# The last batch's sums leave their PSUM banks by ScalarE and are normalised beside the third tile of the self attention

## The chip, the cores and the metric

The kernel runs on one core of one Trainium2 chip. The metric is the device time of one execution in microseconds. Five engines work side by side, each through its own list of instructions, and meet at semaphores: PE (TensorE, the matmuls, with its weight loads listed as PEld), DVE (VectorE), ACT (ScalarE), POOL (GpSimd) and SP (SyncE, which issues most of the DMAs). PE writes its results to eight banks of PSUM; DVE and ACT read them there.

## The reference, cut to what matters

One Perceiver layer over 16 batches of 128 rows and 512 channels, with 2048 context rows for each batch. Three blocks follow each other:

```python
x = x + xattn(layernorm(x), ctx, ctx)        # softmax attention, 16 heads of 32
x = x + self_attn(layernorm(x))              # causal linear attention with relu features, then an MLP
x = x + ffn(layernorm(x))                    # gated, on weights and inputs rounded to 4 bit blocks
# xattn, for each head:  softmax(q k^T / sqrt(32)) v,  then @ wo + bo
```

The change concerns the end of `xattn` and the begin of `self_attn`.

## The kernel before

**The stages.** `attention_phase` goes through the 16 batches one by one, in 16 steps each: scores, exponentials, weighted sums of the values. `self_stage` then goes through 16 tiles, one for each batch: the product with `wo`, the residual, two norms, queries, keys and values, the masked products, the output product and a third norm. `mlp_stage` and `ffn_stage` follow. The order of every engine's work is written out by hand; nothing is planned by a program. `Tile(n, k)` is tile 4n + k; `pipeline` writes the steps for the first four tiles out one by one, then loops over four tiles at a time, then writes out the drain. In step `s` an engine works on tile `s` and on the three tiles ahead of it (`s.back(1)` to `s.back(3)`) at different stages of theirs.

**The last batch.** There is no next batch beside which its sums could be finished. So its weighted sums are collected in PSUM bank 4 and its denominators in bank 5, and the first two tiles of the self attention (`FIRST`, `SECOND`) are worked into its sixteen steps: their product with `wo`, and the first tile's norms. `normalise_last` on DVE takes the reciprocal of bank 5 and multiplies bank 4 by it; `add_bias(LAST)` on POOL adds the value bias; `store(LAST)` on SP writes the result to DRAM, where the last tile's load finds it much later.

**The same banks again.** The self attention numbers its banks in its own way: `bank = [banks[:, k] for k in (0, 7, 6, 2, 3, 4, 5, 1)]`. So `turn_features`, which transposes a tile's query and key features into its banks 5 and 6, writes banks 4 and 5 of PSUM, where the last batch's sums lie. Before the change PE is kept off by the order of DVE's list alone: `turn_features` waits for `phi_q`, and DVE makes that after `normalise_last`.

**The order around it, engine by engine.**

- PE: the last sums (`weigh`, `sum_up`), then `queries`, `keys_values` and `turn_features` of tile 0, then the pipeline from tile 2 on: `turn_input` of tile 1, `query_keys` of tile 0, `input_product` of tile 2, and so on, up to the sums over the masked products of tile 0 (L712, L716), and `turn_features` of tile 1.
- DVE: `turned_lo` of tile 0, `normalise_last`, then `dve_step(Tile(0, 1))`: `input_norm` of tile 1 (it writes `x1`, `u` and `yn`), `phi_q` and `kT` of tile 0. Then `weights_lo` of the fifth weights and the step of tile 2: `input_lo`, `turned_lo` of tile 1, two masks of tile 0, `input_norm` of tile 2, `phi_q` of tile 1, the other two masks.
- POOL: `pool_step(FIRST)`, `add_bias(LAST)`, a wait for five broadcast rows in SBUF, then `pool_step` of tile 1, which begins with `xbo` (`x` plus the output bias); DVE's `x1` needs it.
- ACT: the copy of the turned tile 0 (`yT`), then `relu_k`, `v` and `qT` of tile 0, `weights_hi` of the fifth weights, `input_hi` of tile 2.
- SP: weights 3 and 4 of five, `store(LAST)`, the last two of the five rows (they lie where the queries of the cross attention were), the fifth weights, a wait until the store has landed, then the loads of tile 2 and the pipeline.

Of the kernel before, what the change touches and what calls it, by code (L numbers as in the profile page):

```python
# [5 lines left out]
F32 = mybir.dt.float32  # L6
F32R = mybir.dt.float32r
ACT = mybir.ActivationFunctionType
# [290 lines left out]


def drain(s):

    return s.k if isinstance(s.n, int) and s.n == B // UNROLL else None


def self_stage(nc, sc, banks, att, x, wo, bo, ln1, w_qkv, wo2, ln2, resid, y2, id_t, ones):
# [76 lines left out]

    def sync(sp):
        def step(s):
            if s.exists():
                load_tile(sp, s)
            if drain(s) == 0:
                stage.after.load_first(sp)
            elif drain(s) is not None:  # L390
                stage.after.load_weights(sp, drain(s) + 1)
            e = s.back(4)
            if e.exists():
                sp.wait_ge(r_ready, START + e.count(plus=1))
                sp.dma_start(resid_v[e.n][e.k], r_out[:, e.ring(2)]).then_inc(r_stored[e.ring(2)], 16)
                sp.wait_ge(z_ready, START + e.count(plus=1))
                sp.dma_start(y2_v[e.n][e.k], z_out[:, e.ring(2)]).then_inc(z_stored[e.ring(2)], 16)

        pipeline(nc, sp, step, 4, first=2)
# [13 lines left out]

    def pool_step(pool, s, await_room=None):
        if s.exists():
            pool.wait_ge(x_loaded[s.ring(2)], START + s.back(s.ring(2)).count(8, 16))
            await_count(pool, x1_ready, s.count(plus=-1))
            pool.tensor_tensor(xbo[s.ring(2)][:], x_t[:, s.ring(2)], rows["bo"][:], ALU.add).then_inc(xbo_ready, 1)
            rsqrt(pool, 0, s)
            pool.wait_ge(u_ready, START + s.count(plus=1))  # L420
            pool.tensor_tensor(xu[s.k][:], x1[:], u[s.k][:], ALU.add).then_inc(xu_ready, 1)
            rsqrt(pool, 1, s)
            pool.wait_ge(yn_ready, START + s.count(plus=1))
            pool.tensor_tensor(ys[:], yn[:], rows["s1"][:], ALU.mult).then_inc(ys_ready, 1)
            pool.wait_ge(ys_ready, START + s.count(plus=1))
            await_count(pool, t2, s.count(plus=-1))
            if await_room:
                await_room()
            pool.tensor_tensor(y[:, s.ring(2)], ys[:], rows["b1"][:], ALU.add).then_inc(y_ready, 1)
        e = s.back(3)  # L430
        if e.exists():
            rsqrt(pool, 2, e)
            pool.wait_ge(zn_ready, START + e.count(plus=1))
            pool.tensor_tensor(zs[:], zn[:], rows["s2"][:], ALU.mult).then_inc(zs_ready, 1)
            pool.wait_ge(zs_ready, START + e.count(plus=1))
            await_count(pool, z_stored[e.ring(2)], e.back(e.ring(2)).count(8))
            pool.tensor_tensor(z_out[:, e.ring(2)], zs[:], rows["b2"][:], ALU.add).then_inc(z_ready, 1)

    def gpsimd(pool):
        def step(s):  # L440
            if drain(s) is not None:
                stage.after.weights_lo(pool, drain(s))
            pool_step(pool, s)

        pipeline(nc, pool, step, 3, first=1)
# [7 lines left out]
    def input_hi(act, s):  # L453
        act.wait_ge(att_loaded[s.ring(2)], START + s.back(s.ring(2)).count(8, 16))
        await_count(act, m1, s.count())
        act.activation(attT[0][:], att_t[:, s.ring(2)], ACT.Copy).then_inc(attT_hi, 1)

    def act_step(act, s):
        e = s.back(1)
        if e.exists():  # L460
            act.wait_ge(t2, START + e.count(plus=1))
            act.activation(yT[0][:], bank[1], ACT.Copy).then_inc(yT_hi, 1)
        e = s.back(3)
# [85 lines left out]

    def dve_step(dve, s):  # L550
        e = s.back(1)
        if e.exists() and not (isinstance(e.n, int) and (e.n, e.k) == (0, 0)):
            turned_lo(dve, e)
# [13 lines left out]
        if e.exists():  # L567
            dve.wait_ge(set_up, START + 3)
            mask_products(dve, e, 0)
            mask_products(dve, e, 1)  # L570
        e = s.back(3)
        if e.exists():
# [32 lines left out]

    def vector(dve):
        def step(s):
            if s.exists():
                input_lo(dve, s)
            dve_step(dve, s)  # L610

        dve_step(dve, Tile(0, 1))
        weights_lo(dve, 4)
        pipeline(nc, dve, step, 3, first=2)
# [52 lines left out]

    def tensor(pe):
        def step(s):
# [57 lines left out]
        queries(pe, Tile(0, 0))  # L727
        keys_values(pe, Tile(0, 0))
        turn_features(pe, Tile(0, 0))
        pipeline(nc, pe, step, 3, first=2)  # L730
# [3 lines left out]
    stage.constants, stage.pool_step, stage.rows_loaded = constants, pool_step, rows_loaded  # L734
    stage.weights_hi, stage.input_hi = weights_hi, input_hi
    stage.weights_lo, stage.input_lo, stage.turned_lo = weights_lo, input_lo, turned_lo
# [9 lines left out]
def attention_phase(nc, x, wq, bq, ctx, wk, bk, wv, bv, ident, wo, bo, ln1, w_qkv, wo2, ln2,  # L746
# [23 lines left out]
    with ExitStack() as stack:  # L770
# [5 lines left out]
        pairs = sc.at("x_pairs", [P, HG, 2, S], F32, 81)  # L776
        total = sc.at("x_total", [P, DC, HG, S], F32, 85)
        more_pairs = sc.at("x_more_pairs", [P, HG, 2, S], F32, 101)
        part = sc.at("x_part", [P, HG, S], F32, 93)
# [83 lines left out]
        def _(sp):  # L863
# [12 lines left out]
            def store(i):  # L876
                sp.wait_ge(out_ready, START + (i + 1))
                sp.dma_start(attT[i], out_t[:]).then_inc(stored, 16)

            def macro(i, ahead=True):  # L880
                load_ctx(i + 1, 1)
# [37 lines left out]
            late.load_weights(sp, 3)  # L919
            store(LAST)  # L920
            late.load_last_rows(sp)
            late.load_weights(sp, 4)
            sp.wait_ge(stored, START + 16 * B)
            late.sync(sp)
            late.after.sync(sp)
# [3 lines left out]
        def _(pool):  # L929
# [53 lines left out]
            late.pool_step(pool, FIRST, lambda: pool.wait_ge(scored, START + LAST * NS + (NS - DC + 1)))  # L983
            add_bias(LAST)
            pool.wait_ge(late.rows_loaded, START + 80)
            late.gpsimd(pool)
            late.after.gpsimd(pool)
# [3 lines left out]
        def _(act):  # L991
# [72 lines left out]
            for s in range(NS):  # L1064
# [6 lines left out]
                if s == 7:  # L1071
                    late.input_hi(act, SECOND)
            act.wait_ge(pv_done, START + B * NS)
            late.scalar(act)
            late.after.scalar(act)
# [3 lines left out]
        def _(dve):  # L1079
# [50 lines left out]
            def normalise_last():  # L1130
                dve.wait_ge(den_done, START + B)
                dve.wait_ge(out_ready, START + LAST)
                dve.reciprocal(recip[:], bank[:, 5]).then_inc(recip_ready, 1)
                dve.wait_ge(recip_ready, START + B)
                dve.tensor_tensor(recip[:], bank[:, 4], recip[:], ALU.mult).then_inc(normed, 1)

# [51 lines left out]
            late.turned_lo(dve, FIRST)  # L1188
            normalise_last()
            late.vector(dve)  # L1190
            late.after.vector(dve)
# [3 lines left out]
        def _(pe):  # L1195
# [207 lines left out]
            sum_up(NS - 1)  # L1403
            late.tensor(pe)
            late.after.tensor(pe)
# [884 lines left out]
```

## Time and profile before

| | |
|---|---|
| time, median of 3 runs | 3542.54 us (3541.42 to 3542.59) |
| profiled execution, its own time | 3544.18 us |
| its span, first to last instruction | 3542.4 us |
| mean granted TensorE clock | 0.993 of full speed |
| PE busy | 3448.8 us, 97% of the span |
| DVE, ACT, POOL busy | 1748.1, 1109.2, 2034.7 us |

The profile is that of one execution, and its time stands above the median of the runs; the rows below are on its clock, in microseconds from the start of the span. The self attention begins near 2400. A row in order of time has the start, the duration, the engine, the line of the kernel, the operation with the tiles it writes and reads, the count of instructions merged into it, and in brackets how long the engine stood idle ahead of it and who released it ("issue": it waited for nothing that the profile shows).

### The profile page before, as it was taken

How to read it: one execution, taken by the hardware profiler on the slowest of the kernel's cores; microseconds unless marked ns; L12 is line 12 of the kernel's file. 1: busy time of each engine (PE TensorE's matmuls, PEld its weight loads, DVE VectorE, ACT ScalarE, POOL GpSimd, SP SyncE). 2: the span in 40 equal slices, each digit the busy share in tenths (PEclk: the TensorE clock that was granted, in tenths of full speed). 3: DMA queues.
4: the chain of work that ended last, by engine and by line, in shares of the span. 5: the costliest groups of instructions: out<-in, count | busy, mean ns of one | idle time of the engine just before them, and what ended most of it. 6: DMA issues, size and time to landing. Idle time of an engine off the chain costs nothing.

```text
span 3542.4 us, 77850 instructions
## 1 busy us (share of the span) xinstructions
PE 3448.8 (97%) x32204; PEld 2690.9 (76%) x32204; DVE 1748.1 (49%) x3286; ACT 1109.2 (31%) x1280; POOL 2034.7 (57%) x1174
## 2 busy tenths in 40 slices
PE   7999999999999999999999999998999899989999
PEld 5777777777777777777777777776777788878887
DVE  5323333233332333333323333356888588789997
ACT  2233333333333333333333333351112322321111
POOL 2177877778777777787777877822444500023332
PEclk9999999999999999999999999999999999999999
DMA  3211110110110101111111011021112322410000
GB/s 122 76 40 34 37 34 28 43 42 29 34 46 25 46 28 43 34 37 34 32 39 46 28 43 34 25 76 52 48 53 79 125 98 98 131 65 25 20 22 18
DMA packets 83371, 174.64 MB, mean 49 GB/s; under 512 B 7184, under 2 KB 43152, under 8 KB 73872
## 3 DMA queue, kind: packets, MB, share of 16 engines
q1 hardware_dynamic: 82512, 168.14, 14.1%
q8 instruction: 254, 4.16, 0.5%
q10 hardware_dynamic: 576, 2.10, 0.2%
q14 instruction: 29, 0.24, 0.0%
HBM read 136.39 MB, written 33.82 MB: 48 GB/s over the span
## 4 chain that ended last, share of the span: by engine, by line
PE 87%; DVE 6%; issue 2%; POOL 1%; DMA 1%; ACT 1%; SPq 0%; ACTq 0%; DVEq 0%; POOLq 0%
PE a_bank L92 62%; PE a_bank L1229 7%; PE a_bank L1256 7%; PE a_bank L1244 6%; PE a_bank L1239 2%; DVE s_rden L557 1%; DVE s_am L517 1%; PE a_bank L2206 1%; DVE s_st L104 1%; POOL m_w L1618 0%; DMA m_w_raw<-in_w 0%; PE a_bank L1275 0%; POOL s_rstd L412 0%; ACT x_probsT L1014 0%; DMA m_ff_src<-in_w_ff 0%
## 5 line engine op out<-in xcount | busy, mean ns | idle before, releaser
L1089 DVE TENSOR_REDUCE x_maxima<-a_bank 128x1 f32<-128x512 f32 x960 | 593.0, 682 | 1226.4 <-PE a_bank L1229 1226.4
L92 PE MATMUL a_bank<-x_wv,x_ctx 128*128 128x512 f32 x3072 | 747.7, 397 | 2.5 <-DVE x_maxima L1083 2.5
L92 PE MATMUL a_bank<-x_ctx,x_wk 128*128 128x512 f32 x3072 | 742.3, 396 | 2.0 <-POOL x_ctx L937 2.0
L840 POOL TENSOR_TENSOR x_pairs<-x_probsT 128x1024 f32<-128x1024 f32 x240 | 572.8, 2387 | 273.1 <-ACT x_probsT L1006 273.1
L92 PEld LDWEIGHTS a_bank<-x_wv,x_ctx 128*128 128x128 f32 x3072 | 565.4, 188 | 169.0 <-DVE x_maxima L1089 27.3
L92 PEld LDWEIGHTS a_bank<-x_ctx,x_wk 128*128 128x128 f32 x3072 | 564.8, 188 | 137.9 <-issue 14.1
L1006 ACT ACTIVATE x_probsT<-a_bank 128x2048 f32<-128x2048 f32 x240 | 451.7, 1882 | 329.1 <-PE a_bank L1244 329.1
L999 ACT ACTIVATE x_v<-a_bank 128x512 f32<-128x512 f32 x256 | 152.9, 597 | 612.1 <-PE a_bank L92 612.1
L995 ACT ACTIVATE x_k<-a_bank,x_bk 128x512 f32<-128x512 f32 x256 | 176.2, 688 | 483.8 <-PE a_bank L92 483.8
L937 POOL TENSOR_TENSOR x_ctx<-x_ctx_raw,x_ctx 128x2048 fp32r<-128x2048 f32 x64 | 296.3, 4629 | 5.0
L1229 PE MATMUL a_bank<-x_k,x_q_max 32*128 32x512 f32 x2048 | 283.5, 633 | 2.5 <-DVE x_maxima L1083 2.5
L934 POOL TENSOR_TENSOR x_ctx<-x_ctx_raw,x_one 128x2048 fp32r<-128x2048 f32 x64 | 230.5, 3601 | 95.6 <-DMA x_ctx_raw<-in_ctx 88.5
L1244 PEld LDWEIGHTS a_bank<-x_q,x_k 32*128 32x128 f32 x8192 | 275.8, 186 | 6.9
L1244 PE MATMUL a_bank<-x_q,x_k 32*128 32x128 f32 x8192 | 273.7, 270 | 0.0
L1256 PE MATMUL a_bank<-x_probsT,x_v 128*32 128x128 f32 x8192 | 252.7, 275 | 0.0
L847 POOL TENSOR_TENSOR x_part<-x_pairs 128x512 f32<-128x512 f32 x180 | 230.6, 1281 | 27.6 <-POOL x_pairs L840 26.7
L849 POOL TENSOR_TENSOR x_total<-x_total,x_part 128x512 f32<-128x512 f32 x180 | 230.8, 1282 | 14.1
L1256 PEld LDWEIGHTS a_bank<-x_probsT,x_v 128*32 128x32 f32 x8192 | 215.9, 110 | 26.6 <-DVE x_maxima L1089 11.7
L92 PE MATMUL a_bank<-m_w,m_hT 128*128 128x512 f32 x768 | 187.1, 393 | 5.3 <-DVE m_hT L1686 5.3
L92 PE MATMUL a_bank<-m_yT,m_w 128*128 128x512 f32 x768 | 185.8, 392 | 1.6 <-POOL m_w L1618 1.6
L1625 POOL TENSOR_TENSOR m_r<-m_r,m_b 128x512 f32<-128x512 f32 x16 | 22.3, 1421 | 267.6 <-ACT m_hf L1655 267.6
L92 PEld LDWEIGHTS a_bank<-m_w,m_hT 128*128 128x128 f32 x768 | 144.1, 189 | 36.4 <-DVE m_hT L1686 6.7
(202 smaller groups left out, 3976.0 us busy)
## 6 DMA issues: line engine op xcount, KB each, us to landing
x_ctx_raw<-in_ctx SPq DMA_DIRECT2D x64, 1024.0 KB, 4.9
m_ff_src<-in_w_ff SPq DMA_DIRECT2D x44, 192.0 KB, 2.5
wq_ff<-m_ff_dst SPq DMA_DIRECT2D x44, 192.0 KB, 1.9
m_w_raw<-in_w SPq DMA_DIRECT2D x32, 256.0 KB, 2.8
f_w_in<-wq_ff SPq DMA_DIRECT2D x22, 256.0 KB, 3.5
q_x<-in_x SPq DMA_DIRECT2D x16, 256.0 KB, 4.1
q_all<-q_out SPq DMA_DIRECT2D x16, 256.0 KB, 2.2
x_q_max<-q_all SPq DMA_DIRECT2D x16, 256.0 KB, 5.3
```

What stands on the lines that cost most here:

```text
L92: mm = pe.matmul(out, lhs[a], rhs[b], start=first and n == 0, stop=last and n == 2)
L840: eng.tensor_tensor(pairs[:], probs(i, s)[:, :, 0:2], probs(i, s)[:, :, 2:4], ALU.add).then_inc(paired, 1)
L847: eng.tensor_tensor(part[:], pairs[:, :, 0], pairs[:, :, 1], ALU.add).then_inc(summed, 1)
L849: eng.tensor_tensor(total[:, s % DC], total[:, s % DC], part[:], ALU.add).then_inc(added, 1)
L934: pool.tensor_tensor(ctx_t[0][:, c % 2], ctx_raw[:], one[:].to_broadcast([P, DC, KC]), ALU.mult).then_inc(ctx_hi, 1)
L937: pool.tensor_tensor(ctx_t[1][:, c % 2], ctx_raw[:], ctx_t[0][:, c % 2].bitcast(F32), ALU.subtract).then_inc(ctx_ready, 1)
L995: act.activation(k_t[:, t, cols(c, KC)], bank[:, b], ACT.Identity, bias=bk_t[:, t:t + 1]).then_inc(k_ready, 1)
L1006: act.activation(probs(i, s)[:].rearrange("p j t s -> p (j t s)"), scores.rearrange("p j n -> p (j n)"), ACT.Exp).then_inc(exped, 1)
L1089: dve.tensor_reduce(maxima[:, c, g * HG + j:g * HG + j + 1], banks[:, j], AX.X, ALU.max).then_inc(maxed, 1)
L1229: mm = pe.matmul(banks[:, j], q_max[rows(j), g], k_t[rows(j), g, cols(c, KC)], start=True, stop=True)
L1244: mm = pe.matmul(to[j][:, cols(t, S)], k_t[rows(j), g, cols(c * TPC + t, P)], q_t[rows(j), g], start=False, stop=t == TPC - 1)
L1256: mm = pe.matmul(tops[rows(j), 0, here], v_t[:, c * TPC + t, cols(g * HG + j, DH)], probs(i, s)[:, j, t], start=t == 0 and (s == 0 or not ...
```

## The change

ACT copies banks 4 and 5 into two tiles in SBUF, right after the copy of the turned tile 0, and counts this on `den_out`. PE waits for that count ahead of `turn_features` of tile 0. `normalise_last` reads the copies, and moves on DVE from its place behind `turned_lo` of tile 0 to the step of tile 2, between the first two masks of tile 0 and `input_norm` of tile 2. `add_bias(LAST)` moves on POOL behind `xbo` of tile 2, and POOL's wait for the last two rows to their first use, in the step of tile 3. SP issues the fifth weights right behind the fourth, and then the two rows, once the last scores are done; the store of the last sums, with the wait for its landing, moves behind the loads of tile 2. On ACT the copy `yT` of tile 0 moves out of `act_step` to stand ahead of the two new copies.

```diff
+def nth(s, k):
+    return isinstance(s.n, int) and (s.n, s.k) == (0, k)
...
-    def sync(sp):
+    def sync(sp, store_last):
         def step(s):
             if s.exists():
                 load_tile(sp, s)
+            if nth(s, 2):
+                store_last()
...
-    def pool_step(pool, s, await_room=None):
+    def pool_step(pool, s, await_room=None, add_last_bias=None):
...
             pool.tensor_tensor(xbo[s.ring(2)][:], x_t[:, s.ring(2)], rows["bo"][:], ALU.add).then_inc(xbo_ready, 1)
+            if add_last_bias and nth(s, 2):
+                add_last_bias()
             rsqrt(pool, 0, s)
...
             pool.wait_ge(zn_ready, START + e.count(plus=1))
+            if nth(e, 0):
+                pool.wait_ge(rows_loaded, START + 80)
             pool.tensor_tensor(zs[:], zn[:], rows["s2"][:], ALU.mult).then_inc(zs_ready, 1)
...
+    def turned_hi(act, e):
+        act.wait_ge(t2, START + e.count(plus=1))
+        act.activation(yT[0][:], bank[1], ACT.Copy).then_inc(yT_hi, 1)
+
     def act_step(act, s):
         e = s.back(1)
-        if e.exists():
-            act.wait_ge(t2, START + e.count(plus=1))
-            act.activation(yT[0][:], bank[1], ACT.Copy).then_inc(yT_hi, 1)
+        if e.exists() and not nth(e, 0):
+            turned_hi(act, e)
...
-    def dve_step(dve, s):
+    def dve_step(dve, s, normalise_last=None):
...
             mask_products(dve, e, 0)
             mask_products(dve, e, 1)
+        if normalise_last and nth(s, 2):
+            normalise_last()
...
-    def tensor(pe):
+    def tensor(pe, await_banks):
...
         queries(pe, Tile(0, 0))
         keys_values(pe, Tile(0, 0))
+        await_banks()
         turn_features(pe, Tile(0, 0))
...
+        last_sums, last_den = sc.at("x_last_sums", [P, D], F32, 73), sc.at("x_last_den", [P, D], F32, 75)
...
+            def store_last():
+                store(LAST)
+                sp.wait_ge(stored, START + 16 * B)
...
             late.load_weights(sp, 2)
             late.load_weights(sp, 3)
-            store(LAST)
+            late.load_weights(sp, 4)
+            sp.wait_ge(scored, START + B * NS)
             late.load_last_rows(sp)
-            late.load_weights(sp, 4)
-            sp.wait_ge(stored, START + 16 * B)
-            late.sync(sp)
+            late.sync(sp, store_last)
...
             late.pool_step(pool, FIRST, lambda: pool.wait_ge(scored, START + LAST * NS + (NS - DC + 1)))
-            add_bias(LAST)
-            pool.wait_ge(late.rows_loaded, START + 80)
-            late.gpsimd(pool)
+            late.gpsimd(pool, lambda: add_bias(LAST))
...
             act.wait_ge(pv_done, START + B * NS)
+            late.turned_hi(act, FIRST)
+            act.wait_ge(den_done, START + B)
+            act.activation(last_sums[:], bank[:, 4], ACT.Copy).then_inc(den_out, 1)
+            act.activation(last_den[:], bank[:, 5], ACT.Copy).then_inc(den_out, 1)
             late.scalar(act)
...
             def normalise_last():
-                dve.wait_ge(den_done, START + B)
+                dve.wait_ge(den_out, START + LAST + 2)
                 dve.wait_ge(out_ready, START + LAST)
-                dve.reciprocal(recip[:], bank[:, 5]).then_inc(recip_ready, 1)
+                dve.reciprocal(recip[:], last_den[:]).then_inc(recip_ready, 1)
                 dve.wait_ge(recip_ready, START + B)
-                dve.tensor_tensor(recip[:], bank[:, 4], recip[:], ALU.mult).then_inc(normed, 1)
+                dve.tensor_tensor(recip[:], last_sums[:], recip[:], ALU.mult).then_inc(normed, 1)
...
             late.turned_lo(dve, FIRST)
-            normalise_last()
-            late.vector(dve)
+            late.vector(dve, normalise_last)
...
-            late.tensor(pe)
+            late.tensor(pe, lambda: pe.wait_ge(den_out, START + LAST + 2))
```

## Rows read from the trace of the kernel before

**Rows 1.** The page: the span, and the busy time of each engine.
```profile
span 3542.4 us, 77850 instructions
...
PE 3448.8 (97%) x32204; PEld 2690.9 (76%) x32204; DVE 1748.1 (49%) x3286; ACT 1109.2 (31%) x1280; POOL 2034.7 (57%) x1174
```

**Rows 2.** Waits, 2385 to 2470: us in total, times, longest.
```profile
POOL x_out L943 <- DVE x_recip L1135: 17.8, 1, 17.8
...
PE a_bank L620 <- DVE s_phi_q L580: 11.3, 1, 11.3
...
DVE s_x L528 <- POOL s_xbo L418: 8.5, 1, 8.5
```

**Rows 3.** DVE in order of time: start, us, line, operation, [idle before <-releaser].
```profile
2398.83 0.69 DVE L548 TENSOR_TENSOR s_yT<-a_bank,s_yT 128x512 fp32r<-128x512 f32 x1 [3.28 <-ACT s_yT L462]
2399.44 3.35 DVE L1133 RECIPROCAL x_recip<-a_bank 128x512 f32<-128x512 f32 x1
2402.82 0.69 DVE L1135 TENSOR_TENSOR x_recip<-a_bank,x_recip 128x512 f32<-128x512 f32 x1
2412.02 0.69 DVE L528 TENSOR_TENSOR s_x<-a_bank,s_xbo 128x512 f32<-128x512 f32 x1 [8.51 <-POOL s_xbo L418]
...
2418.58 0.68 DVE L580 TENSOR_SCALAR s_phi_q<-a_bank 128x512 f32<-128x512 f32 x1
...
2426.31 1.28 DVE L517 TENSOR_TENSOR s_am<-a_bank,s_causal 128x512 f32<-128x512 f32 x2
...
2430.49 0.69 DVE L528 TENSOR_TENSOR s_x<-a_bank,s_xbo 128x512 f32<-128x512 f32 x1 [2.90 <-PE a_bank L92]
...
2437.68 1.28 DVE L517 TENSOR_TENSOR s_am<-a_bank,s_causal 128x512 f32<-128x512 f32 x2
```

**Rows 4.** POOL in order of time.
```profile
2384.15 1.61 POOL L429 TENSOR_TENSOR s_y<-s_ys,s_b 128x512 f32<-128x512 f32 x1 [0.62 <-PE a_bank L1244]
...
2403.59 1.04 POOL L943 TENSOR_TENSOR x_out<-x_recip,x_bv 128x512 f32<-128x512 f32 x1 [17.84 <-DVE x_recip L1135]
...
2420.09 1.27 POOL L429 TENSOR_TENSOR s_y<-s_ys,s_b 128x512 f32<-128x512 f32 x1
```

**Rows 5.** PE in order of time.
```profile
2399.58 8.45 PE L92 MATMUL a_bank<-s_w,s_yT 128*128 128x512 f32 x36 [0.57 <-DVE s_yT L548]
...
2419.32 1.12 PE L620 MATMUL a_bank<-x_id,s_phi_q 128*128 128x128 f32 x4 [11.29 <-DVE s_phi_q L580]
...
2425.85 4.60 PE L92 MATMUL a_bank<-s_w,s_attT 128*128 128x512 f32 x12 [2.06 <-DVE s_attT L522]
...
2439.88 1.08 PE L712 MATMUL a_bank<-s_am,s_v 128*32 128x128 f32 x32
...
2441.74 0.66 PE L620 MATMUL a_bank<-x_id,s_phi_q 128*128 128x128 f32 x4
```

**Rows 6.** ACT in order of time.
```profile
2405.35 0.60 ACT L471 ACTIVATE s_relu_k<-a_bank 128x512 f32<-128x512 f32 x1 [6.55 <-PE a_bank L92]
...
2420.47 0.60 ACT L476 ACTIVATE s_qT<-a_bank 128x512 f32<-128x512 f32 x1 [11.81 <-PE a_bank L620]
...
2442.44 0.60 ACT L476 ACTIVATE s_qT<-a_bank 128x512 f32<-128x512 f32 x1 [1.86 <-PE a_bank L620]
...
2465.65 0.63 ACT L456 ACTIVATE s_attT<-s_att 128x512 fp32r<-128x512 f32 x1 [2.53 <-issue]
```

**Rows 7.** Tiles `x_recip` and `s_attT`: count, ns min/median/max, first and last start.
```profile
L1120 DVE RECIPROCAL x_recip<-x_den x15: 3341/3342/3344, 331.9 to 2335.3; 128x512 f32<-128x512 f32 x15
...
L522 DVE TENSOR_TENSOR s_attT<-s_att,s_attT x16: 684/1357/1780, 2353.5 to 2693.9; 128x512 fp32r<-128x512 f32 x16
```

**Rows 8.** One stretch: us; busy PE, PEld, DVE, ACT, POOL; granted clock, DMA, GB/s.
```profile
2425.80:2430.20 4.40, 4.35 (x12) 3.44 (x13) 1.79 (x3) 0.00 (x0) 0.00 (x0) 0.61 0.39 125
```

**Rows 9.** Landing of the stores from `x_out`, then of the loads of `s_att`.
```profile
DMA to landing us min/median/max: 2.0/2.0/2.1
...
DMA to landing us min/median/max: 2.6/2.8/10.0
```

More of the change, by code:

```diff
@@ L437, in pool_step, with gpsimd @@
             pool.tensor_tensor(z_out[:, e.ring(2)], zs[:], rows["b2"][:], ALU.add).then_inc(z_ready, 1)
-    def gpsimd(pool):
+    def gpsimd(pool, add_last_bias):
         def step(s):
@@ L442, in step @@
                 stage.after.weights_lo(pool, drain(s))
-            pool_step(pool, s)
+            pool_step(pool, s, add_last_bias=add_last_bias)
         pipeline(nc, pool, step, 3, first=1)
@@ L548, in turned_lo @@
         dve.tensor_tensor(yT[1][:], bank[1], yT[0][:].bitcast(F32), ALU.subtract).then_inc(yT_lo, 1)
-    def dve_step(dve, s):
+    def dve_step(dve, s, normalise_last=None):
         e = s.back(1)
-        if e.exists() and not (isinstance(e.n, int) and (e.n, e.k) == (0, 0)):
+        if e.exists() and not nth(e, 0):
             turned_lo(dve, e)
@@ L604, in dve_step, with vector @@
             dve.tensor_scalar(kT[:], bank[6], eps_k, None, ALU.add).then_inc(kT_ready, 1)
-    def vector(dve):
+    def vector(dve, normalise_last):
         def step(s):
@@ L609, in step @@
                 input_lo(dve, s)
-            dve_step(dve, s)
+            dve_step(dve, s, normalise_last)
         dve_step(dve, Tile(0, 1))
@@ L734, in self_stage @@
     stage.constants, stage.pool_step, stage.rows_loaded = constants, pool_step, rows_loaded
-    stage.weights_hi, stage.input_hi = weights_hi, input_hi
+    stage.weights_hi, stage.input_hi, stage.turned_hi = weights_hi, input_hi, turned_hi
     stage.weights_lo, stage.input_lo, stage.turned_lo = weights_lo, input_lo, turned_lo
```

## The prediction

> **What bounds the kernel now.** I read the page first: the span, and that TensorE (PE) is busy in nearly all of it [rows 1]. So only a stretch in which PE stands still can give time back. The list of waits, over the stretch where the attention ends and the self attention begins, names one that is far longer than its neighbours: PE waits 11.3 us for `s_phi_q` of VectorE (DVE) [rows 2]. The other two rows there say why DVE was late: it waited 8.5 us for `s_xbo` of GpSimd (POOL), and POOL had waited 17.8 us for the last batch's normalised sums before it could go on [rows 2]. Then I read each engine in order of time through that stretch, to lay the steps on one clock.
>
> The chain in the rows of PE, DVE and POOL, where the reader is to see each engine take over from the last: DVE finishes `turned_lo` of the first tile at 2399.52, then does the reciprocal (2399.44, 3.35) and the multiply (2402.82, 0.69) [rows 3]; POOL adds the bias from 2403.59 to 2404.63 [rows 4]; SP then stores the sums, loads the last two rows and much else, and only when these rows have landed may POOL form `s_xbo`, so that DVE starts the second tile's `x1` at 2412.02 [rows 3]. Its `phi_q` of the first tile is queued behind that whole chain and ends at 2418.58 + 0.68 = 2419.26 [rows 3]. PE had ended its queries, keys and values at 2399.58 + 8.45 = 2408.03 and starts again at 2419.32 [rows 5].
>
> **The change part by part.**
>
> *Banks freed by ScalarE (ACT).* Two copies of 128x512 out of a bank, and one wait in PE's queue. Copies of that shape and source take 0.60 each on ACT [rows 6]. The last sums are done before PE starts its queries at 2399.58, so the copies are over by about 2398.8 + 2 x 0.6 + 0.3 = 2400.3 (2398.8 is where ACT's `yT` copy ends, since DVE's next step starts at 2398.83). PE asks for them at 2408.0, 7.7 us later, and ACT's next own work comes at 2405.35 [rows 6]. Cost zero; the cover is PE's 8.45 us of products, and without it it would be 1.2 to 1.5. Below nothing it cannot go, as nothing that ACT did is taken away.
>
> *POOL and SP in another order.* POOL's add of the last bias and its wait for the rows leave the place ahead of the second tile's `s_xbo`. POOL is then ready for that at the end of the first tile's `y`, 2384.15 + 1.61 = 2385.8 [rows 4]; its input was asked for, by SP's listing, ahead of the third weights, long before. SP issues the fifth weights, the rows and the third tile's two loads as soon as the scores are done, instead of behind the store. So nothing but DVE's own queue holds the second tile's `x1`.
>
> *DVE loses 4.1 us there.* `x1` takes the place of the reciprocal: 2399.44 instead of 2412.02, 12.58 earlier. With the row's distances, `phi_q` ends at 2419.26 - 12.58 = 2406.68, and POOL's `y` of the second tile at 2420.09 + 1.27 - 12.58 = 2408.78 [rows 3, 4]. PE needs the first at 2408.0 and the second after two groups of transposes (0.66 and less each, so about 0.9 later) [rows 5]. Neither is late: PE goes on at 2408.0 instead of 2419.32, a gain of **11.32**.
>
> *Until the third tile's product.* From PE's restart to ACT's `qT` it was 2420.47 - 2419.32 = 1.15, as the four transposes took 1.12; where PE had not stood still it is 2442.44 - 2441.74 = 0.70, with 0.66 for the transposes [rows 5, 6]. Gain **0.45**; `qT` at 2408.7. Behind it stand, in a row, ACT's split of the fifth weights, DVE's half of it, the third tile's split, and then DVE's first two masks, 2426.31 - 2420.47 = 5.84 after `qT`, and PE's product of the third tile, 5.38 after it [rows 3, 5, 6]. None of this changes: the product at 2414.1, the masks from 2414.55 to 2415.83. PE stands still some 3 us ahead of that product (2.06 before).
>
> *The normalisation in its new place.* It follows the masks: the reciprocal at 2415.75, the multiply 3.38 later at 2419.13, each step starting about 0.08 before the row ahead of it ends, as in the old place [rows 3]. The reciprocal now reads SBUF: the fifteen others of this shape that do so took 3.34 [rows 7], so that price stays. The multiply reads two SBUF tensors: 0.68 is the shortest that DVE took for such a pair of inputs, 1.78 the longest [rows 7]; I take 0.69, because POOL, whose next step waits for this very result, is idle then. The third tile's `x1` follows at 2419.74. From masks to `x1` that is 5.19, against 4.18 before, where DVE waited for PE's product and so hid some of it [rows 3]. Loss **1.01**.
>
> *Who is last at the next meeting.* PE's sums of the first tile (L712) need DVE's last two masks. These start 7.19 after `x1` and take 1.28 [rows 3], so they end at 2428.21; PE itself is there at 2414.1 + 14.03 = 2428.1 [rows 5]. Before, they ended 0.92 ahead of PE; now DVE is last, by 0.1. L712 starts at 2428.27 instead of 2439.88: from `x1` to L712 8.53 instead of 9.39, gain **0.86**. The product's time is the unknown here: 4.60 in its row, with a mean granted clock of 0.61 of full speed [rows 5, 8], that is a mix of the 1.2 and 2.4 GHz levels after PE had stood still. At full clock a product of 12 matmuls takes 8.45 / 3 = 2.8, at the lower level throughout 5.6. The first changes nothing, as DVE is last; the second puts L712 at 2429.1, 0.9 later.
>
> **Sum:** 11.32 + 0.45 - 1.01 + 0.86 = 11.62. From L712 on all runs as before: the next tile's load is issued when the last sums are stored. The store starts at 2419.82 + 1.12 = 2420.9 (POOL's add lies 0.08 to 1.12 behind the multiply [rows 3, 4]), lands 2.1 later [rows 9], and the load issued then lands by 2425.8 in the usual 2.8 [rows 9]. ACT asks for it behind its next `qT`, at least 2.56 after L712 [rows 5, 6], so from 2430.8. The wait in POOL's queue has only the third tile's first `rstd` behind it, which cannot come before `x1`. The profiled execution took 3544.18, 1.78 more than its span; less 11.6 that is 3532.6. The median of the runs shown, 3542.54, stands 1.64 lower, and I predict against that: **3530.9**.
>
> **A rule weighed against the trace.** With its two inputs in SBUF the multiply could be 1.1 slower, as the longest row says. The Trainium skill (GPSIMD Engine Reference, Key points) says that GpSimd and VectorE share SBUF interfaces, and contend where a VectorE instruction has two SBUF inputs. By the rule, POOL working beside the multiply would make L712 1.1 later and the time 3532.0; the trace agrees, with 1.36 as the median of that line in the steady tiles [rows 7], where POOL works beside it.
>
> **The rivals.**
>
> *Entry into the loop changes.* ACT stood idle for 2.53 ahead of the fifth tile's split, waiting for nothing that the profile shows, and PE then waited for it [rows 6]. This is where ACT enters its loop over tiles. ACT's stream grows by two copies and a wait ahead of that loop, so the place of the loop in the code shifts. If the idle time is gone, another 2.5 is gained: 3528.4; if a second engine gets one, 3533.4. The Trainium skill (Runtime: NRT & Kernel Launch, Instruction fetch mechanics) says that a taken branch out of the fetched window stalls for a fetch; by that rule either could follow from a few instructions more, and no row here shows which. Against it: the shift is tiny. Chance 0.10.
>
> *The fourth tile's load comes late (the other side).* SP now waits, between the third and the fourth tile's loads, until the last sums are stored. A load issued at 2423.0 is wanted from 2430.8 on, so 7.8 are free; the longest landing was 10.0 [rows 9], under heavy traffic. That would leave 9.4 of gain: 3533.1. Only when it lands later than 2430.8 + 11.6, 19 us after issue, is the kernel slower than before; a landing of 28 us, gain -8.6, would give 3551. Partly late 0.05, slower 0.03.
>
> *The second tile does not come forward.* Something else than `s_xbo` holds `x1`: its product is done before the first tile's turn, and POOL is free from 2385.8, so nothing shows it. Then the 11.32 stay, and the moved normalisation is hidden or costs 1: 3542.5 to 3543.5. Chance 0.04. That the gain is given back at some later meeting, where something with a fixed time is last, would look alike, 3540 to 3543: chance 0.03; no transfer is still out then that the change does not move too.
>
> **How the numbers follow.** The likeliest has 0.75; its own range is 3529.5 to 3533 (the half clock, +0.9, the multiply, +1.1, and the scatter of the runs, 1.2). With the loop's two cases and the partly late load, the range is 3527.8 to 3534.8; what lies outside is the late load, the step that doesn't come forward, and a stall of a few us that no row shows. 0.2%, about what a measurement of this kernel can tell from no change, is 7.1 us, so faster means under 3535.4: 0.88 (0.75 + 0.10 and part of the late load). The same: 0.09. Slower: 0.03.
>
> **What would show it.** In the changed profile: PE's `phi_q` transposes right behind the values, with no wait and in about 0.6; `s_xbo` of the second tile behind the first `y`, near 2386; `x1` of the second tile right behind `turned_lo`; ACT's two copies before 2401; reciprocal and multiply between the masks and the third `x1`, with DVE's wait for the product gone; L712 near 2428.3 and everything behind it 11.6 earlier. It is wrong if PE has a new wait of several us in the third or fourth tile, or if the distance from L712 to the end has grown.

## The result, and the profile after

| | before | after |
|---|---|---|
| time, median of 8 runs each | 3541.98 us (3540.34 to 3543.53) | 3531.45 us (3529.38 to 3532.32) |
| ratio of the times | | 0.9969, 95% interval 0.9959 to 0.9979 |
| profiled execution, time and span | 3544.18, 3542.4 us | 3531.86, 3530.1 us |

The kernel is 10.5 us faster, 0.3%; 3530.9 was forecast. The page of the changed kernel, against [rows 1]: the span is 12.3 us shorter, and PE works as long as before.

```profile
span 3530.1 us, 77853 instructions
...
PE 3448.5 (98%) x32204; PEld 2692.4 (76%) x32204; DVE 1752.6 (50%) x3286; ACT 1110.1 (31%) x1282; POOL 2033.7 (58%) x1174
```

The two profiled executions do not reach the changed place at the same time: PE starts the first tile's queries at 2399.58 before and at 2398.53 after, though nothing ahead of it has been changed in what PE does. In the ten profiles of this study that start lies between 2396.25 and 2400.18. So all that follows is measured from it: PE's sums over the first tile's masked products (L712 before, L728 after) come **40.30 us** after the queries' start before, **29.44 us** after it in the changed kernel. That is 10.86 us less. From the sums to the end of the span it is 1102.5 and 1102.1, within the 1100.0 to 1102.7 of the ten profiles. So the stretch between the two marks holds the effect as far as these profiles can tell, and it agrees with the medians. The rest of the 12.3 us lies ahead of the queries (1.05) and in that scatter.

The list of waits between 2384 and 2429 (us in total, times, longest), against [rows 2]: PE's 11.3 us for `s_phi_q` and DVE's 8.5 us for `s_xbo` are gone. POOL still waits for the last batch's sums, but nothing of the second tile is behind that wait. The longest wait of PE is now that for the third tile's split input.

```profile
POOL x_out L964 <- DVE x_recip L1158: 9.7, 1, 9.7
...
PE a_bank L92 <- DVE s_attT L536: 3.0, 1, 3.0
```

DVE in order of time, against [rows 3]. The second tile's `x1` (L542) stands right behind `turned_lo`; reciprocal and multiply stand between the masks (L531) and the third `x1`, which now waits for nothing:

```profile
2397.79 0.69 DVE L562 TENSOR_TENSOR s_yT<-a_bank,s_yT 128x512 fp32r<-128x512 f32 x1 [3.27 <-ACT s_yT L471]
2398.39 0.68 DVE L542 TENSOR_TENSOR s_x<-a_bank,s_xbo 128x512 f32<-128x512 f32 x1
...
2404.98 0.68 DVE L596 TENSOR_SCALAR s_phi_q<-a_bank 128x512 f32<-128x512 f32 x1
...
2413.35 1.28 DVE L531 TENSOR_TENSOR s_am<-a_bank,s_causal 128x512 f32<-128x512 f32 x2
2414.55 3.34 DVE L1156 RECIPROCAL x_recip<-x_last_den 128x512 f32<-128x512 f32 x1
2417.92 0.69 DVE L1158 TENSOR_TENSOR x_recip<-x_last_sums,x_recip 128x512 f32<-128x512 f32 x1
2418.53 0.68 DVE L542 TENSOR_TENSOR s_x<-a_bank,s_xbo 128x512 f32<-128x512 f32 x1
...
2425.72 1.28 DVE L531 TENSOR_TENSOR s_am<-a_bank,s_causal 128x512 f32<-128x512 f32 x2
```

POOL, against [rows 4]: `s_xbo` of the second tile at 2384.68, behind the first `y`; the bias (L964) behind the multiply.

```profile
2383.11 1.61 POOL L438 TENSOR_TENSOR s_y<-s_ys,s_b 128x512 f32<-128x512 f32 x1 [0.61 <-PE a_bank L1266]
2384.68 1.26 POOL L425 TENSOR_TENSOR s_xbo<-s_x,s_bo 128x512 f32<-128x512 f32 x1
...
2406.51 1.27 POOL L438 TENSOR_TENSOR s_y<-s_ys,s_b 128x512 f32<-128x512 f32 x1
...
2418.69 1.04 POOL L964 TENSOR_TENSOR x_out<-x_recip,x_bv 128x512 f32<-128x512 f32 x1 [9.67 <-DVE x_recip L1158]
```

ACT, against [rows 6]: the two copies are over at 2399.11, over 7 us before PE needs the banks. The last row is the entry into the loop of tiles, with the idle time that stood there before as well.

```profile
2398.03 0.60 ACT L1095 ACTIVATE x_last_sums<-a_bank 128x512 f32<-128x512 f32 x1 [0.28 <-PE a_bank L1290]
2398.52 0.59 ACT L1096 ACTIVATE x_last_den<-a_bank 128x512 f32<-128x512 f32 x1
...
2407.52 0.59 ACT L490 ACTIVATE s_qT<-a_bank 128x512 f32<-128x512 f32 x1
...
2453.89 0.63 ACT L467 ACTIVATE s_attT<-s_att 128x512 fp32r<-128x512 f32 x1 [2.67 <-issue]
```

PE, against [rows 5], and under it, against [rows 8], two stretches (us; busy PE, PEld, DVE, ACT, POOL; granted clock; DMA share; GB/s):

```profile
2398.53 8.46 PE L92 MATMUL a_bank<-s_w,s_yT 128*128 128x512 f32 x36 [0.57 <-DVE s_yT L562]
2406.83 0.60 PE L636 MATMUL a_bank<-x_id,s_phi_q 128*128 128x128 f32 x4
...
2408.74 1.16 PE L644 MATMUL a_bank<-s_qT,s_kT 32*128 32x128 f32 x16 [0.24 <-DVE s_kT L620]
2412.89 5.49 PE L92 MATMUL a_bank<-s_w,s_attT 128*128 128x512 f32 x12 [2.99 <-DVE s_attT L536]
2418.18 3.12 PE L92 MATMUL a_bank<-s_w,s_yT 128*128 128x512 f32 x12
...
2427.97 1.08 PE L728 MATMUL a_bank<-s_am,s_v 128*32 128x128 f32 x32
```

```profile
2412.80:2418.20 5.40, 5.31 (x13) 4.17 (x14) 5.37 (x6) 0.00 (x0) 0.00 (x0) 0.50 0.01 3
2418.20:2428.00 9.80, 9.80 (x57) 7.62 (x55) 7.12 (x21) 0.60 (x1) 6.06 (x7) 0.98 0.41 135
```

The transposes of `phi_q` follow the values without a wait and take 0.60 instead of 1.12. PE then waits 2.99 for the third tile's input and does that product in 5.49 us, at a granted clock of 0.50, which is the 1.2 GHz level from its begin to its end. At the sums no wait is shown: DVE's masks ended at 2425.72 + 1.28 = 2427.00, PE came 0.97 later.

The same product two tiles on, at the entry into the loop, follows a wait of 2.50 in both kernels (before, then after), and takes 4.50 and 4.61:

```profile
2467.46 4.50 PE L92 MATMUL a_bank<-s_w,s_attT 128*128 128x512 f32 x12 [2.50 <-DVE s_attT L522]
```

```profile
2455.56 4.61 PE L92 MATMUL a_bank<-s_w,s_attT 128*128 128x512 f32 x12 [2.50 <-DVE s_attT L536]
```

### The profile page after: what moved, and what is told of

The parts are those of the page before. It is cut to its first block, busy times and chain, and to the rows that moved or that the text cites. A ratio compares the mean times of both kernels' runs of the same rounds, so it can differ in the third digit from the quotient of the medians.

```text
span 3530.1 us, 77853 instructions
## 1 busy us (share of the span) xinstructions
PE 3448.5 (98%) x32204; PEld 2692.4 (76%) x32204; DVE 1752.6 (50%) x3286; ACT 1110.1 (31%) x1282; POOL 2033.7 (58%) x1174
## 4 chain that ended last, share of the span: by engine, by line
PE 88%; DVE 7%; issue 2%; DMA 1%; POOL 1%; ACT 1%; SPq 0%; ACTq 0%; DVEq 0%; POOLq 0%
PE a_bank L92 63%; PE a_bank L1251 7%; PE a_bank L1278 7%; PE a_bank L1266 6%; PE a_bank L1261 2%; DVE s_rden L571 1%; DVE s_am L531 1%; PE a_bank L2228 1%; DVE s_st L104 0%; PE a_bank L1297 0%; POOL s_rstd L419 0%; DMA m_ff_src<-in_w_ff 0%; PE a_bank L2175 0%; DVE s_yT L562 0%; DMA x_raw<-in_xwq 0%
## 5 line engine op out<-in xcount | busy, mean ns | idle before, releaser
L92 PE MATMUL a_bank<-x_wv,x_ctx 128*128 128x512 f32 x3072 | 748.0, 397 | 2.5 <-DVE x_maxima L1106 2.5
L92 PE MATMUL a_bank<-x_ctx,x_wk 128*128 128x512 f32 x3072 | 742.5, 396 | 0.9 <-POOL x_ctx L958 0.9
L92 PEld LDWEIGHTS a_bank<-x_wv,x_ctx 128*128 128x128 f32 x3072 | 565.9, 188 | 168.4 <-DVE x_maxima L1112 27.3
L92 PEld LDWEIGHTS a_bank<-x_ctx,x_wk 128*128 128x128 f32 x3072 | 565.3, 188 | 136.2 <-issue 12.9
L92 PE MATMUL a_bank<-m_w,m_hT 128*128 128x512 f32 x768 | 186.0, 391 | 4.6 <-DVE m_hT L1708 4.6
L92 PE MATMUL a_bank<-m_yT,m_w 128*128 128x512 f32 x768 | 185.5, 392 | 1.6 <-POOL m_w L1640 1.6
L92 PEld LDWEIGHTS a_bank<-m_w,m_hT 128*128 128x128 f32 x768 | 143.4, 188 | 35.7 <-DVE m_hT L1708 6.3
```

The lines of the kernel that those rows point to most:

```text
L92: mm = pe.matmul(out, lhs[a], rhs[b], start=first and n == 0, stop=last and n == 2)
```

## The experiments

Theory A: the stall came from `s_xbo`, which POOL's order held behind the last bias and the rows; behind the change, PE's wait ahead of the third product and the clock that falls in it set the pace, and DVE has some time to spare. Rivals: it was DVE's 4.1 us of normalisation (B), or the banks themselves; the product is slow because of other work beside it, not because PE stood idle (C). Every row below is of PE in order of time unless it says otherwise; the first of each fence is the queries' start.

| kernel | queries to sums, us | expected under A | time, us | runs |
|---|---|---|---|---|
| before | 40.30 | | 3541.98 | 8 |
| copies_only | 40.94 | 41.0 | 3543.62 | 1 |
| order_only | 32.76 | 31.2 to 32.8 | 3535.66 | 10 |
| after; after_again | 29.44; 29.22 | 29.4 | 3531.45; 3532.15 | 8; 6 |
| reciprocal_twice | 31.83 | 31.8 | 3532.76 | 1 |
| filled_gap | 28.66 | 28.5 | 3532.75 | 1 |
| fifth_early | 26.97 | 25.1 | 3528.71 | 4 |
| fifth_early_norm_later | 26.92 | 23.8 | 3530.24 | 6 |
| fifth_in_step | 23.74 | 23.9 | 3524.50 | 5 |

The runs of before that the experiments were timed against gave 3542.38 (17 runs; order_only, after_again and the two named fifth_early) and 3542.30 (8 runs; the others). A single run tells nothing of 2 us; there the distance is what counts.

**Which part of the change gives the time: order_only and copies_only.**

```diff
# order_only, against the changed kernel; normalise_last reads banks 4 and 5 again
-            act.wait_ge(den_done, START + B)
-            act.activation(last_sums[:], bank[:, 4], ACT.Copy).then_inc(den_out, 1)
-            act.activation(last_den[:], bank[:, 5], ACT.Copy).then_inc(den_out, 1)
...
             late.turned_lo(dve, FIRST)
-            late.vector(dve, normalise_last)
+            normalise_last()
+            late.vector(dve, None)
...
-            late.tensor(pe, lambda: pe.wait_ge(den_out, START + LAST + 2))
+            late.tensor(pe, lambda: None)
```

> Only the order on GpSimd and SyncE is the new one; the normalisation stays at its old place on VectorE, reads the banks itself, and ScalarE copies nothing. The measure is the distance from PE's start of the first tile's queries to its first sums over masked products: 40.30 us before the change, 29.44 after it. Theory A (the stall came from the second tile's xbo, held behind the last bias and the rows): VectorE's second x1 follows the multiply, some 3.9 us after the queries' start instead of 12.4; PE's wait for phi_q shrinks from 11.3 to about 2.7; the sums come at 31.2 to 32.8, the time is 7.5 to 9 us under the kernel before, near 3533.5. Theory B (the 4.1 us of VectorE's normalisation ahead of the second tile were the stall): little is gained without moving it, the sums come at 36 or later and the time is less than 5 us under the kernel before.

```profile
2398.98 8.45 PE L92 MATMUL a_bank<-s_w,s_yT 128*128 128x512 f32 x36 [0.57 <-DVE s_yT L562]
2410.14 0.66 PE L636 MATMUL a_bank<-x_id,s_phi_q 128*128 128x128 f32 x4 [2.71 <-DVE s_phi_q L596]
...
2412.24 1.11 PE L636 MATMUL a_bank<-x_id,s_y 128*128 128x128 f32 x4 [1.00 <-POOL s_y L438]
...
2417.06 5.24 PE L92 MATMUL a_bank<-s_w,s_attT 128*128 128x512 f32 x12 [1.70 <-DVE s_attT L536]
...
2431.74 1.08 PE L728 MATMUL a_bank<-s_am,s_v 128*32 128x128 f32 x32
```

The wait for `phi_q` is 2.71, as A has it, and the sums come 7.5 us earlier than before; the time is 6.7 lower, ratio 0.998 (0.9971 to 0.9990). The distance is at the far end of what A expected, the time a little outside it: with 2.71, 1.00 and 1.70 of waits close together the product takes 5.24. B's mark, 36 or later, is not reached. So the order on POOL and SP is worth 7.5 of the 10.9 by itself; freeing the banks and moving the normalisation, on top of it, give the other 3.3. The move without the new order cannot run: `x1` of the second tile needs `xbo`, which would stand on POOL behind the bias, which needs the normalisation, which would stand on DVE behind that `x1`.

```diff
# copies_only, against the changed kernel: old place of the normalisation, old order on POOL and SP
             late.turned_lo(dve, FIRST)
-            late.vector(dve, normalise_last)
+            normalise_last()             # reads the copies
+            late.vector(dve, None)
...
-            late.gpsimd(pool, lambda: add_bias(LAST))
+            add_bias(LAST)
+            pool.wait_ge(late.rows_loaded, START + 80)
+            late.gpsimd(pool, None)
... (SP likewise: store(LAST) and the two rows at their old places)
```

> Only ScalarE's two copies, PE's wait for them, and the normalisation from the copies, at its old place on VectorE; GpSimd and SyncE keep the old order. Theory A: nothing is gained; the reciprocal waits for the second copy and starts 0.6 to 0.8 us later, and with it the bias, the rows, the second xbo and x1, so the sums come at 41.0 us after the queries' start instead of 40.3. Rival (the banks, held until the normalisation is done, kept PE off): the sums come well under 40, as PE may enter its transposes when the copies are done.

```profile
2399.41 8.45 PE L92 MATMUL a_bank<-s_w,s_yT 128*128 128x512 f32 x36 [0.57 <-DVE s_yT L562]
2419.82 1.08 PE L636 MATMUL a_bank<-x_id,s_phi_q 128*128 128x128 f32 x4 [11.96 <-DVE s_phi_q L596]
...
2440.35 1.08 PE L728 MATMUL a_bank<-s_am,s_v 128*32 128x128 f32 x32
```

The copies alone cost 0.64 us. PE may enter its transposes when the banks are out, and waits 11.96 for `phi_q` all the same. The banks were not what held it; the copies only make it safe to move the rest.

**Who is last behind the change: reciprocal_twice and filled_gap.**

```diff
# reciprocal_twice
+        spare = sc.at("x_spare", [P, D], F32, 77)
...
+                dve.reciprocal(spare[:], last_den[:])
                 dve.reciprocal(recip[:], last_den[:]).then_inc(recip_ready, 1)
```

> The changed kernel with the reciprocal of the last denominators done a second time, into a spare tile, in the same place on VectorE; the result is the same. VectorE's third x1 comes 3.3 us later. Theory A (PE is last at the sums by about 1 us, VectorE has that much to spare): the sums come at 31.8 us after the queries' start, 2.4 later than with one reciprocal. Rival, the prediction's own account (VectorE is last there by 0.1): all 3.3 us show, and the sums come at 32.7.

```profile
2399.15 8.46 PE L92 MATMUL a_bank<-s_w,s_yT 128*128 128x512 f32 x36 [0.57 <-DVE s_yT L562]
...
2430.98 1.08 PE L728 MATMUL a_bank<-s_am,s_v 128*32 128x128 f32 x32 [2.36 <-DVE s_am L531]
```

The third `x1` started 23.2 us after the queries' start instead of 20.0, 3.2 later, and the sums come 2.4 later, not at the rival's 32.7: DVE had 0.8 us to spare. PE now waits 2.36 for the masks. It starts 0.15 behind their end, so 0.97 between the two in the changed kernel are some 0.8 to spare.

```diff
# filled_gap, ahead of the third tile's product
+            if nth(s, 2):
+                pe.wait_ge(v_ready, START + 1)
+                for _ in range(12):
+                    pe.matmul(bank[7], w_t[1][0][:, 0, 0:P], w_t[2][0][:, 0], start=True, stop=True)
             if s.exists():
                 input_product(pe, s)
```

> The changed kernel with twelve matmuls more on PE (weights against weights, 128x512, into the bank of the next tile's values, which nobody reads before it is written anew), issued where PE waits 3.0 us for the third tile's product. Theory A (the product is slow because PE stood idle ahead of it): the twelve take about 2.9 us and fill the wait, the product then takes 3.0 us instead of 5.5, PE comes to the sums before VectorE, and the sums come at 28.5 us after the queries' start instead of 29.4, held by VectorE's masks. Theory C (the product is slow because of what the other engines do beside it): the product still takes about 5.5 us and the sums stay at 29.4 or later.

PE, and the stretch of the product with its granted clock of 1.00, the 2.4 GHz level:

```profile
2399.68 8.47 PE L92 MATMUL a_bank<-s_w,s_yT 128*128 128x512 f32 x36 [0.57 <-DVE s_yT L562]
...
2410.99 3.01 PE L701 MATMUL a_bank<-s_w,s_w 128*128 128x512 f32 x12
2414.06 3.02 PE L92 MATMUL a_bank<-s_w,s_attT 128*128 128x512 f32 x12
...
2428.34 1.08 PE L732 MATMUL a_bank<-s_am,s_v 128*32 128x128 f32 x32 [1.79 <-DVE s_am L531]
```

```profile
2414.00:2417.00 3.00, 2.95 (x14) 2.45 (x14) 3.00 (x5) 0.00 (x0) 0.00 (x0) 1.00 0.03 5
```

With PE kept at work the same product takes 3.02 instead of 5.49, with the same masks and reciprocal on DVE beside it. That refutes C for this product. PE is now first at the sums and waits 1.79 for DVE's masks; the sums come 0.8 earlier than in the changed kernel, which is DVE's time to spare once more. The Trainium skill (TensorE: Matmul & The Clock Gate, Part 1, What's actually happening) says that the throttled state is the default and that activity releases it; by that rule filler work keeps the speed, and the trace agrees: 0.50 in the product without it, 1.00 with it.

**A version without the wait: fifth_early, fifth_early_norm_later, fifth_in_step.** In all three ACT's half of the fifth weights stands behind its two copies. They differ in where DVE does its half, and the normalisation. They are set beside the changed kernel, run again:

> The changed kernel as it is, on the same chip as the others. All theories: about 3531.5 us, 10.5 under the kernel before; the sums 29.4 us after the queries' start; PE's product of the third tile again 5.0 to 5.6 us behind a wait of 3.0, and PE, not VectorE, last at the sums by about 1 us.

It gave 3532.15, ratio 0.9968 (0.9955 to 0.9980), the sums 29.22 after the queries' start, the product 5.43 behind a wait of 3.00.

```diff
# fifth_early, against the changed kernel: ACT, then DVE
         act_step(act, Tile(0, 1))
-        weights_hi(act, 4)
...
             act.activation(last_den[:], bank[:, 5], ACT.Copy).then_inc(den_out, 1)
+            late.weights_hi(act, 4)
...
             dve.tensor_scalar(phi_q[:], bank[0], 0.0, eps_k, ALU.max, ALU.add).then_inc(q_ready, 1)
+        if nth(s, 1):
+            weights_lo(dve, 4)
...
         dve_step(dve, Tile(0, 1))
-        weights_lo(dve, 4)
```

> The changed kernel, with the split of the fifth weights moved forward: ScalarE's half right behind its two copies, VectorE's half right behind the first phi_q, both in time that stood idle. Theory A (what PE lost behind the change is its wait of 3.0 us ahead of the third tile's product, and the slow clock that follows it): PE goes into that product without a wait, the product takes 3.0 instead of 5.5, and VectorE, with the normalisation in its step, is now last at the sums, by 1 to 1.5 us; the sums come 25.1 us after the queries' start, and the time is near 3527. Theory C (the product is slow for another reason than the wait, such as other engines at the same memory): it still takes 5 us or more, and the sums come at 26.4 or later.

PE, then POOL, then DVE, then the stretch of the product (granted clock 0.62):

```profile
2396.25 8.46 PE L92 MATMUL a_bank<-s_w,s_yT 128*128 128x512 f32 x36 [0.57 <-DVE s_yT L561]
...
2407.48 0.65 PE L636 MATMUL a_bank<-x_id,s_y 128*128 128x128 f32 x4 [1.90 <-POOL s_y L438]
...
2409.16 4.61 PE L92 MATMUL a_bank<-s_w,s_attT 128*128 128x512 f32 x12
...
2423.22 1.08 PE L728 MATMUL a_bank<-s_am,s_v 128*32 128x128 f32 x32
```

```profile
2404.24 3.19 POOL L438 TENSOR_TENSOR s_y<-s_ys,s_b 128x512 f32<-128x512 f32 x1
```

```profile
2403.30 3.00 DVE L523 TENSOR_TENSOR s_w<-s_w_raw,s_w 128x2048 fp32r<-128x2048 f32 x1
```

```profile
2409.10:2413.60 4.50, 4.50 (x16) 3.51 (x13) 4.50 (x4) 0.00 (x0) 0.00 (x1) 0.62 0.02 4
```

A miss: the wait right ahead of the product is gone, but a wait of 1.90 for POOL's `y` has come up two short groups ahead of it, and the product takes 4.61. By the marks set beforehand the run decides nothing between A and C: the sums come where C had put them, 26.4 or later, and the product lies between the two. The rows of POOL and DVE say where the new wait came from: beside DVE's split, which reads two tensors in SBUF, POOL's `y` took 3.19 us instead of 1.27, and the split 3.00 instead of 2.29. I had counted DVE's idle time as free and not asked what POOL did in it. The Trainium skill (GPSIMD Engine Reference, Key points) names this contention, for VectorE instructions with two SBUF inputs; the trace agrees, and the 1.9 us that it cost POOL are more than the 1.1 by which DVE's line varied in [rows 7]. The ratio is 0.9961 (0.9946 to 0.9976), the sums 2.5 us earlier than in the changed kernel.

```diff
# fifth_early_norm_later, against fifth_early; the two copies lie elsewhere in SBUF
-        if normalise_last and nth(s, 2):
-            normalise_last()
...
             mask_products(dve, e, 2)
             mask_products(dve, e, 3)
+        if normalise_last and nth(s, 2):
+            normalise_last()
# store_last and add_last_bias: nth(s, 3) for nth(s, 2)
```

> As fifth_early, and the normalisation moved on from between the third tile's first masks and its x1 to behind the second pair of masks, where VectorE stood idle for 4.0 us; the bias on GpSimd and the store on SyncE one step later. Theory A: the third x1 follows its product at once, PE is last at the sums, 23.8 us after the queries' start; nothing waits longer behind it, since the 4.0 us of normalisation fill the 4.0 idle; the time is near 3526, 5.5 under the changed kernel. Rival: the normalisation now holds the second tile's kT and with it PE's next products, and up to 4 us come back as a new wait, so that the time is between 3527 and 3530.

```profile
2400.18 8.46 PE L92 MATMUL a_bank<-s_w,s_yT 128*128 128x512 f32 x36 [0.57 <-DVE s_yT L561]
...
2413.09 4.61 PE L92 MATMUL a_bank<-s_w,s_attT 128*128 128x512 f32 x12
...
2427.10 1.08 PE L728 MATMUL a_bank<-s_am,s_v 128*32 128x128 f32 x32
```

The wait for `y` and the slow product are the same, and so is the distance, within 0.05. In `fifth_early` the masks had ended 0.14 ahead of the sums, so DVE and PE were level there, and moving DVE's work out of the way could gain next to nothing. Nor did the new place hold `kT`: PE's next products had 0.45 of wait there, 0.44 before. A wait of 0.25 for an `x1` is new a few groups further on. Neither A's number nor its rival's mechanism showed; the ratio, 0.9966 (0.9954 to 0.9978), is not told apart from fifth_early's.

```diff
# fifth_in_step, against fifth_early_norm_later
-        if nth(s, 1):
-            weights_lo(dve, 4)           # behind phi_q
...
             mask_products(dve, e, 0)
             mask_products(dve, e, 1)
+        if nth(s, 2):
+            weights_lo(dve, 4)
```

> The changed kernel, with ScalarE's half of the fifth weights right behind its two copies, VectorE's half between the third tile's first masks and its x1, where GpSimd is idle, and the normalisation behind the second masks (bias and store one step later). Theory A: GpSimd's y takes its 1.27 us again (3.19 in fifth_early, beside VectorE's split), so PE has no wait over 0.3 us from the queries to the third product, that product takes 3.0 us, and the sums come 23.9 us after the queries' start, against 26.9 in fifth_early; the second kT is 0.5 us late behind the normalisation; the time is 5 us under the changed kernel, near 3527. Theory C: the product still takes 4.6 us, and the sums come at 25.5.

```profile
2400.13 8.46 PE L92 MATMUL a_bank<-s_w,s_yT 128*128 128x512 f32 x36 [0.57 <-DVE s_yT L561]
...
2410.34 1.16 PE L644 MATMUL a_bank<-s_qT,s_kT 32*128 32x128 f32 x16 [0.22 <-DVE s_kT L621]
2411.43 3.04 PE L92 MATMUL a_bank<-s_w,s_attT 128*128 128x512 f32 x12
...
2423.87 1.08 PE L728 MATMUL a_bank<-s_am,s_v 128*32 128x128 f32 x32
...
2428.31 1.16 PE L644 MATMUL a_bank<-s_qT,s_kT 32*128 32x128 f32 x16 [1.04 <-DVE s_kT L621]
```

Here POOL is idle beside the split. The only wait up to the product is 0.22, the product takes 3.04, and the sums come 5.7 us earlier than in the changed kernel. So what made the product slow in `fifth_early` was the wait: with the wait gone, it runs at full speed beside a split on DVE. The last row is the price, 1.04 for `kT` behind the normalisation, where 0.44 stood; 0.23 more goes at an `x1` a few groups on. The product with that wait (L92, from `s_anT`) comes 36.35 us after the queries' start instead of 41.14, so 4.8 us are left of the 5.7. The time is 3524.5, ratio to before 0.9951 (0.9937 to 0.9966). That is the best of the kernels here, 17.8 us under the one before. Its interval and the changed kernel's overlap, but its five runs (3523.13 to 3529.08) all lie under the fourteen of the changed kernel (3529.38 to 3533.36).

## Why the prediction was right, and where it was not

The measured 3531.45 lies 0.55 from the forecast and inside the range, for the reason given; one term of the sum was mis-sized. That it lies so near is in part luck: the gain was forecast as 11.6 and is 10.5 by the medians, and half of that miss is offset because the kernel before came to 3541.98 over eight runs, 0.56 under the median of three that the forecast started from. Term by term, on the two traces:

| term of the sum | predicted | measured |
|---|---|---|
| PE's restart, from the queries' start | 11.32 | 19.74 - 8.30 = 11.44 |
| restart to `qT` | 0.45 | 1.15 - 0.69 = 0.46 |
| `qT` to the masks | 0 | 5.84 - 5.83 = 0.01 |
| masks to the third `x1` | -1.01 | 4.18 - 5.18 = -1.00 |
| third `x1` to the sums | 0.86 | 9.39 - 9.44 = -0.05 |
| sum | 11.62 | 10.86 |

- **Banks freed, POOL's and SP's order, DVE's 4.1 us:** as predicted. The copies ended at 2399.11 and cost nothing, covered by PE's products; `copies_only` shows what they cost without the rest. `phi_q` was ready 1.2 us ahead of PE, as the distances said. `order_only` adds what the prediction did not split: 7.5 us are the order's, 3.3 the rest's.
- **The normalisation in its new place:** 3.34 and 0.69, the multiply not slowed, POOL idle beside it. The third `x1` comes 5.18 after the masks, 5.19 was predicted.
- **Who is last at the next meeting:** here the step failed. It had DVE last by 0.1, with a product of 4.60 as in the row of before. The product took 5.49, and the queries behind it 3.12 instead of 2.90, so PE was last by 0.97. The bound was stated (5.6 for a product wholly at the lower level, the sums 0.9 later); the value taken was that of the row before, between the two levels, and the product came out at the lower one. That row stood in another place: a wait of 2.06 ahead of it where the change made 2.99, and 6 us earlier the stall of 11.29. I had written "some 3 us" for the new wait, and still took the row's clock. `filled_gap` shows the cause, PE's standing idle, and `reciprocal_twice` the 0.8 us that DVE has to spare. How much a wait costs in the product behind it is not shown by its length: at the entry into the loop, behind waits of 2.50 to 2.61, that product took 4.20 to 5.48 in the ten profiles. What decides within that stays open.
- **The rivals:** the entry into the loop cost ACT 2.67 (2.53 before), and 2.27 to 2.39 in the eight kernels of the experiments, so nothing above that scatter was gained or lost there (the changed kernel, run again, had 2.29); what it is was not tried and stays open. The store landed, and the fourth tile's load went out, at 2421.77, 9 us before ACT split that input at 2431.03. The second tile did come forward, and nothing that shows above the scatter of 2.7 us was given back up to the end.

## What to carry to other kernels

Look for the work that stands in an engine's queue ahead of something urgent without being needed by it: here a bias for the last batch and two rows that are used some 50 us later held the next tile, and putting them behind it gave most of the gain. When a change turns one wait of PE into another, do not take the next matmuls' time from the row at the same place: work the sum out at both levels of the clock, and see who is last in either case. Here waits of nearly one length were followed by 4.20 to 5.48. And ahead of moving an instruction of DVE that reads two tensors in SBUF into DVE's idle time, look whether POOL is at work in it: in `fifth_early` it was, and 2.5 us were gained where 4.3 had been expected.

## What the runs showed of the hardware

- PE behind waits, by the product of 12 matmuls of 128x512, which takes 3.0 us at a granted clock of 1.00. Behind waits of 2.99 and 3.00 in the changed kernel it took 5.49 and 5.43, at 0.50 over its whole length: 3.0 us for the wait, 2.4 to 2.5 more behind it.
- Shorter waits were followed by slow products too: 4.61 at 0.62 two groups behind a wait of 1.90 (`fifth_early`; those two groups still ran at 1.00), 4.50 at 0.63 behind 2.50 (before, at the entry into the loop), 5.48 at 0.50 behind 2.60 (`fifth_early_norm_later`, same place), 5.24 behind 1.70 (`order_only`, where the clock had been at 0.50 since waits of 2.71 and 1.00). Behind a wait of 0.22 it stayed at 1.00 (`fifth_in_step`).
- POOL's add of 128x512 took 3.19 us beside a 128x2048 subtraction on DVE with two inputs in SBUF (`fifth_early`), 1.27 alone; DVE's took 3.00 instead of 2.29. In `order_only` POOL's add of the bias took 3.08 beside the same subtraction, 1.04 alone, and there DVE's kept its 2.29. In these three overlaps the instruction that started first kept its time, and the other ended 2.15, 1.13 and 0.90 us after the first one's end, each 0.14 less than it takes alone. In `fifth_early` they started in the order POOL's `ys` (2402.86), the subtraction (2403.30), POOL's `y` (2404.24); in `order_only` the subtraction (2413.26), then the bias (2413.37).
